# Setup reordered around the keys, two passes of the attention output joined into one, and a weight split moved to GpSimd, in a gated cross-attention block

**Trace summary.** The page is one execution under the profiler, slowest core; times in us unless marked ns, Lnnn a source line. Parts: engine busy times, 40 slices in busy tenths (PEclk is TensorE's granted clock), DMA queues, the critical chain, the costliest instruction groups (busy, mean ns, idle before and its releaser), DMA issues.

```text
span 356.2 us, 5269 instructions
## 1 busy us (share of the span) xinstructions
PE 326.3 (92%) x2016; PEld 291.1 (82%) x2016; DVE 230.4 (65%) x512; ACT 163.9 (46%) x330; POOL 104.2 (29%) x99
## 2 busy tenths in 40 slices
PE   0499928999999999999899999999999999999995
PEld 0248826888899999999798889999999997887795
DVE  2847961645676887887798886566676564631760
ACT  3456752542545444544664743434347325630411
POOL 8230004000432445443325554322432522000121
PEclk9999996999999999999999999999999999999998
DMA  5990000005000000000000000000000015000011
GB/s 162 391 326 2 2 1 0 2 0 203 35 0 2 0 1 2 3 0 0 3 0 3 0 2 0 2 0 2 0 2 1 3 36 172 0 0 2 0 61 63
DMA packets 9652, 13.18 MB, mean 37 GB/s; under 512 B 955, under 2 KB 8537, under 8 KB 9561
## 3 DMA queue, kind: packets, MB, share of 16 engines
q1 hardware_dynamic: 9265, 12.81, 10.8%
q10 hardware_dynamic: 296, 0.01, 0.0%
q0 software_dynamic: 64, 0.01, 0.0%
HBM read 10.72 MB, written 2.10 MB: 36 GB/s over the span
## 4 chain that ended last, share of the span: by engine, by line
PE 75%; DVE 14%; ACT 5%; issue 2%; DMA 2%; POOL 2%; SPq 0%; POOLq 0%; DVEq 0%; ACTq 0%
PE ps L1348 20%; PE ps L1349 19%; PE ps L1350 19%; PE ps L1538 4%; PE ps L1488 4%; PE ps L1421 3%; DMA resid<-in_x_dram 2%; PE ps L1695 2%; DVE small L1021 1%; PE ps L1466 1%; DVE Wml L1161 1%; PE ps L1435 1%; DVE small L993 1%; DVE E L1049 1%; DVE small L1070 1%
## 5 line engine op out<-in xcount | busy, mean ns | idle before, releaser
L567 POOL TENSOR_TENSOR E<-E,small 128x1248 f32<-128x1248 f32 x16 | 36.4, 2275 | 54.5 <-DVE small L1058 54.5
L1348 PE MATMUL ps<-VWh,ph 128*128 128x256 f32 x160 | 46.7, 292 | 2.3 <-DVE pl L1096 2.1
L1350 PE MATMUL ps<-VWh,pl 128*128 128x256 f32 x160 | 45.2, 283 | 0.0
L1349 PE MATMUL ps<-VWl,ph 128*128 128x256 f32 x160 | 45.2, 283 | 0.0
L772 ACT ACTIVATE ph<-ps 128x512 fp32r<-128x512 f32 (+1 forms) x48 | 23.5, 524 | 46.8 <-PE ps L1538 46.8
L1348 PEld LDWEIGHTS ps<-VWh,ph 128*128 128x128 f32 x160 | 30.5, 190 | 4.8 <-issue 4.0
L1096 DVE TENSOR_TENSOR pl<-ps,ph 128x512 fp32r<-128x512 f32 (+1 forms) x48 | 27.1, 592 | 10.9 <-ACT ph L772 10.9
L1348 PE MATMUL ps<-Ah,xnh 128*128 128x390 f32 (+1 forms) x96 | 33.9, 354 | 0.0
L1349 PE MATMUL ps<-Al,xnh 128*128 128x390 f32 (+1 forms) x96 | 33.8, 352 | 0.0
L1350 PE MATMUL ps<-Ah,xnl 128*128 128x390 f32 (+1 forms) x96 | 33.8, 352 | 0.0
L1348 PE MATMUL ps<-Wqh,xnh 128*128 128x512 f32 x64 | 27.6, 431 | 6.5 <-DVE xf L1016 6.4
(11 more groups left out here) (192 smaller groups left out, 820.8 us busy)
## 6 DMA issues: line engine op xcount, KB each, us to landing
resid<-in_x_dram SPq DMA_DIRECT2D x4, 512.0 KB, 7.9
Wkv_s<-in_L_xattn_Wkv_dram SPq DMA_DIRECT2D x2, 1024.0 KB, 9.5
out_dram<-yo SPq DMA_DIRECT2D x3, 512.0 KB, 4.3
wq_raw<-in_L_xattn_Wq_dram SPq DMA_DIRECT2D x1, 1024.0 KB, 9.5
wqT<-in_L_xattn_WqT_dram SPq DMA_DIRECT2D x1, 1024.0 KB, 14.4
Wo_s<-in_L_xattn_Wo_dram SPq DMA_DIRECT2D x1, 1024.0 KB, 15.8
wp_raw<-in_L_ffn_Wp_dram SPq DMA_DIRECT2D x1, 1024.0 KB, 5.8
wm_raw<-in_L_ffn_Wm_dram SPq DMA_DIRECT2D x1, 1024.0 KB, 7.9
```

What stands on the lines that cost most here:

```text
L567: pool.tensor_tensor(E[:, t % 2, 0:PACK].rearrange("p (h j) -> p h j", h=HEADS), E[:, t % 2, 0:PACK].rearrange("p (h j) -> p h j", h=HEADS ...
L1348: pe.matmul(dst, lh, rh, start=first, stop=False)
L1349: pe.matmul(dst, lh, rl, start=False, stop=False)
L1350: return pe.matmul(dst, ll, rh, start=False, stop=last)
```

**Old kernel.**

- time, median of 3: 357.89 us (357.85 to 358.18)
- profiled execution: its own time, its span: 358.0 us, 356.2 us
- mean granted TensorE clock: 0.988 of full
- TensorE (PE) busy: 326.3 us (92%)
- VectorE (DVE) busy: 230.4 us (65%)
- ScalarE (ACT) busy: 163.9 us (46%)
- GpSimd (POOL) busy: 104.2 us (29%)
- chain that ended last, by engine: PE 75%, DVE 14%, ACT 5%, DMA 2%, POOL 2%, issue 2%

**Computes.**

```python
def attention(x, context, ...):
    xn = layer_norm(x, ln_in_g, ln_in_b)
    cn = layer_norm(context, ln_ctx_g, ln_ctx_b)
    q = xn @ Wq
    k, v = jnp.split(cn @ Wkv, 2, axis=-1)
    # heads split; the null key and value appended
    q = l2_normalize(q) * q_scale
    k = l2_normalize(k) * k_scale
    attn = softmax(einsum('bhid,bhkd->bhik', q, k) * 8.0)
    out = einsum('bhik,bhkd->bhid', attn, v)      # heads joined again
    return layer_norm(out @ Wo, ln_out_g, ln_out_b)

def ffn_pass(xc, Wm, Wp, ...):                    # first pass: the first 1024 of 3072 hidden columns
    h = relu(einsum('btc,fc->btf', xc, Wm) * active)
    x_new = einsum('btf,cf->btc', h, Wp)
    ...                                            # top-k of a small network of the mean of x_new

x = x + tanh(g_xattn) * attention(layernorm(x), ctx, ...)
x = x + tanh(g_ffn) * ffn(layernorm(x), Wm, Wp, Wc1, Wc2)
```

**Patch.**

- Setup: the context gets a norm chain of its own on VectorE (`context_norm`), ahead of that of x; its scaled copies move from VectorE to ScalarE. On TensorE `keys` come ahead of `turn_x`, and jobs of `wq_times_keys` and `values_times_wo` are put in another order among `queries` and `turn_x`, with other PSUM banks. GpSimd clears VB in four pieces, after the first norm of x.
- VW holds high and low halves side by side. `attend` multiplies the high probabilities by both in one matmul of 512 columns and the low probabilities by the high half in one of 256. The bank's two halves are summed in two steps: ScalarE copies one to `ob`, VectorE adds the other (`add_halves`).
- The split Wm goes where the first chunks of x were; its high half is made earlier (tiles 4 and 6), its low half by GpSimd in quarters instead of VectorE. The low halves of the hidden tiles take the place it had.
- At the end a few projections and one hidden tile stand in another order, and the last waits on the stores come after the flag's branch.

```diff
         VWB = KT * D * 4
-        VWh = [place(f"VWh{b}", [P, KT, D], F32R, o_vw + 2 * VWB * b) for b in range(B)]
-        VWl = [place(f"VWl{b}", [P, KT, D], F32R, o_vw + 2 * VWB * b + VWB) for b in range(B)]
+        VW = [place(f"VW{b}", [P, KT, 2, D], F32R, o_vw + 2 * VWB * b) for b in range(B)]
+        VWh, VWl = ([VW[b][:, :, a, :] for b in range(B)] for a in range(2))
         top[0] += 2 * VWB * B
...
-        Wmh = place("Wmh", [P, DK, ITER], F32R, o_a)
-        Wml = place("Wml", [P, DK, ITER], F32R, o_a + DK * ITER * 4)
-        assert 2 * DK * ITER * 4 <= 2 * AB
+        Wmh = place("Wmh", [P, DK, ITER], F32R, o_xn)
+        Wml = place("Wml", [P, DK, ITER], F32R, o_xn + DK * ITER * 4)
+        assert 2 * DK * ITER * 4 <= QC * XN
         Wph = place("Wph", [P, FT, D], F32R, o_wq)
...
         hh_a = place("hh_a", [P, FT, CW], F32R, o_vw)
-        hl_a = place("hl_a", [P, FT, CW], F32R, o_xn)
+        hl_a = place("hl_a", [P, FT, CW], F32R, o_a)
         hh_b = place("hh_b", [P, FT, CW], F32R, o_a + 2 * AB)
         hl_b = place("hl_b", [P, FT, CW], F32R, o_vw + 2 * VWB)
-        assert HW <= 2 * AB and HW <= QC * XN and HW + DK * CW * 4 <= 2 * VWB
+        assert HW <= 2 * AB and HW + DK * CW * 4 <= 2 * VWB
         hh = [hh_a, hh_a, hh_b, hh_a]
...
         VWJ = [(b, m) for b in range(B) for m in range(0, KT, 2)]
-        VW_BANK = [(2, 3, 7, 5)[n % 4] for n in range(len(VWJ))]
-        QP = [(0, 1), (2, 3), (2, 3), (0, 1), (2, 3)] + [(0, 1)] * (TILES - 5)
+        VW_BANK = [(2, 3)[n % 2] for n in range(len(VWJ))]
+        QP = [(0, 1), (2, 3), (2, 3)] + [(0, 1)] * (TILES - 3)
         KTB = ((6, 4), (0, 1))
         KBK = ((5, 6), (2, 3))
-        XB = (4, 7, 2, 3, 6, 1, 1, 1)
+        XB = (4, 7, 0, 1, 6, 1, 1, 1)
...
                 sp.dma_start(ot[c][:, k0:k1, :], yo[:, c % 2, k0:k1, :]).then_inc(done, 16)
-            sp.wait_ge(y_last, 16)
-            for c in range(CH):
-                sp.wait_ge(y_out[c], 16)
             sp.wait_ge(flag_ready, 1)
...
                 sp.nop()
+            sp.wait_ge(y_last, 16)
+            for c in range(CH):
+                sp.wait_ge(y_out[c], 16)
...
             pool.memset(KB[:, :, :, :], 0.0).then_inc(zeroed, 1)
-            pool.memset(VB[:, :, :, :], 0.0).then_inc(zeroed, 1)
+            pool.wait_ge(nbx_ready, 1)
+            for i in range(0, PAIRS, 2):
+                pool.memset(VB[:, i:i + 2, :, :], 0.0).then_inc(zeroed, 1)
...
+            def quarters(n):
+                return [slice(n // 4 * i, n // 4 * i + n // 4) for i in range(4)]
+            def wm_low(h):
+                pool.wait_ge(wm_hi, h + 1)
+                pool.wait_ge(pe_scores, 3 * (6 + 2 * h))
+                for w in quarters(ITER):
+                    pool.tensor_tensor(Wml[:, h, w], wm_raw[:, h, w], Wmh[:, h, w].bitcast(F32),
+                                       ALU.subtract).then_inc(wm_lo, 1)
             def wp_low(h):
                 pool.wait_ge(wp_hi, h + 1)
-                pool.tensor_tensor(Wpl[:, 4 * h:4 * h + 4, :], wp_raw[:, 4 * h:4 * h + 4, :],
-                                   Wph[:, 4 * h:4 * h + 4, :].bitcast(F32), ALU.subtract).then_inc(wp_lo, 1)
+                for j in range(4 * h, 4 * h + 4):
+                    pool.tensor_tensor(Wpl[:, j, :], wp_raw[:, j, :], Wph[:, j, :].bitcast(F32),
+                                       ALU.subtract).then_inc(wp_lo, 1)
...
                 normalise(t)
+                if t in (6, 7):
+                    wm_low(t - 6)
                 if t in (9, 10):
...
-            def first_z(g):
+            def first_z(g, k0=0, k1=CT):
...
                     act.wait_ge(pe_xT, 2)
-                for t in range(CT * g, CT * g + CT):
+                for t in range(CT * g + k0, CT * g + k1):
                     act.activation(z[:, t % CT, :], resid[:, t, :], ACT.Identity, scale=rs_x[:, t:t + 1],
                                    bias=nb_x[:, t:t + 1]).then_inc(z_first, 1)
+            def context():
+                act.wait_ge(nbc_ready, 1)
+                for b in range(B):
+                    act.activation(cz[:, b, :], cx[:, b, :], ACT.Identity, scale=rs_all[0:J, b:b + 1],
+                                   bias=nb_all[0:J, b:b + 1]).then_inc(cz_ready, 1)
+            def context_turned():
+                act.wait_ge(qk_ready, 1)
+                act.wait_ge(pe_czT, 1)
+                for k in range(DK):
+                    act.activation(cT[:, k, :], ps[:, 5, B * J * k:B * J * k + B * J], ACT.Identity,
+                                   scale=cx_gb[:, 0, k:k + 1], bias=cx_gb[:, 1, k:k + 1]).then_inc(cT_ready, 1)
...
                 i0, n = VG[g]
-                act.wait_ge(zeroed, 2)
+                act.wait_ge(zeroed, 1 + PAIRS // 2)
                 act.wait_ge(pe_v, g + 1)
...
                 act.wait_ge(pe_vw, s + 1)
-                act.activation(ob[:, s % 2, :], ps[:, BV, 0:D], ACT.Copy).then_inc(o_copied, 1)
+                act.activation(ob[:, s % 2, :], ps[:, BV, D:2 * D], ACT.Copy).then_inc(o_copied, 1)
...
                 act.wait_ge(wm_in, 32)
-                act.wait_ge(pe_scores, 3 * TPB)
+                act.wait_ge(pe_scores, 3 * 4)
                 act.activation(Wmh[:, h, :], wm_raw[:, h, :], ACT.Copy).then_inc(wm_hi, 1)
...
+            context()
+            context_turned()
             first_z(0)
...
             squares(2)
-            first_z(1)
             for n in range(3):
                 a_high(n)
+            first_z(1, 0, 2)
             squares(3)
+            a_high(3)
+            values_out(0)
+            first_z(1, 2, 4)
+            for n in range(4, 7):
+                a_high(n)
+            values_out(1)
+            a_high(7)
+            xn_high(2)
+            a_high(8)
+            values_out(2)
+            query_norms(0)
+            a_high(9)
+            xn_high(3)
+            a_high(10)
+            a_high(11)
             for n in range(3, 6):
-                a_high(n)
-            query_norms(0)
-            xn_high(2)
-            xn_high(3)
+                values_out(n)
             squares(4)
-            for n in range(6, 12):
-                a_high(n)
+            values_out(6)
+            values_out(7)
             squares(5)
             norm_x(4)
-            for n in range(len(VWJ)):
-                values_out(n)
+            values_out(8)
+            values_out(9)
             squares(6)
...
                 exps(t)
+                if t in (7, 8):
+                    ffn_in(0, 2 * t - 14, 2 * t - 12)
                 if t in TURN:
...
                     hidden_high(n + 1)
-                if t == 8:
-                    ffn_in(0)
+                if t in (4, 6):
+                    wm_high(t // 2 - 2)
                 attention_out(t - 1)
...
                     xc_high(0)
-                if t == 7:
-                    wm_high(0)
-                    wm_high(1)
                 if t == 9:
...
                 hidden_high(2 * FT + j)
+            hidden_high(2 * FT + 6)
             xc_high(3)
-            for j in range(6, FT):
-                hidden_high(2 * FT + j)
+            hidden_high(2 * FT + 7)
             for j in range(FT):
...
-            def variances_in(b0, n, ctx):
-                if ctx:
-                    put(dve.tensor_scalar(vr_x[0:J, 0, 0:B], mv_x[0:J, 0:B, 1], LN_EPS, None, ALU.add))
+            def variances_in(b0, n):
                 do(dve.tensor_scalar(vr_x[:, 0, b0:b0 + n], mv_x[:, b0:b0 + n, 1], 1.0 + LN_EPS, LN_EPS * LN_EPS,
...
-            def first_norm():
-                dve.memset(vr_x[:, :, 0:B], 1.0).then_inc(filled, 1)
-                dve.memset(mv_x[:, 0:B, :], 0.0).then_inc(filled, 1)
-                dve.wait_ge(filled, 2)
+            def context_norm():
                 dve.wait_ge(ctx_dma, 16)
                 for b in range(B):
-                    put(dve.bn_stats(st_x[0:J, b, :], cx[:, b, :]))
+                    (put if b < B - 1 else do)(dve.bn_stats(st_x[0:J, b, :], cx[:, b, :]))
+                for b in range(B):
+                    (put if b < B - 1 else do)(dve.bn_aggr(mv_x[0:J, b, :], st_x[0:J, b, :]))
+                do(dve.tensor_scalar(vr_x[0:J, 0, 0:B], mv_x[0:J, 0:B, 1], LN_EPS, None, ALU.add))
+                rsqrt(dve, do, rs_all[0:J, 0:B], vr_x[0:J, 0, 0:B], vr_x[0:J, 1, 0:B])
+                dve.scalar_tensor_tensor(nb_all[0:J, 0:B], mv_x[0:J, 0:B, 0], -1.0, rs_all[0:J, 0:B],
+                                         ALU.mult, ALU.mult).then_inc(nbc_ready, 1)
+            def first_stats(k0, k1):
                 dve.wait_ge(x_in[0], 16)
-                for k in range(CT):
-                    (put if k < CT - 1 else do)(dve.bn_stats(st_x[:, B + k, :], resid[:, k, :]))
-                for b in range(B):
-                    put(dve.bn_aggr(mv_x[0:J, b, :], st_x[0:J, b, :]))
+                for k in range(k0, k1):
+                    put(dve.bn_stats(st_x[:, B + k, :], resid[:, k, :]))
+            def first_norm():
```

(152 more changed lines are left out.)

**Effect.** Faster: a run takes 4.7% less time than it did.

The changed kernel takes 341.19 us (median of 4, 340.73 to 341.81), the kernel before beside it 357.97 us. The ratio is 0.953, with a 95% interval of 0.9515 to 0.9548: 16.8 us less, where 341.5 us was forecast. The profiled execution of the changed kernel has a span of 339.4 us; TensorE was busy 321.6 us of it (95%), and the mean granted clock was 1.00 of full.

A forecast was written before the change was run, and what follows sets the result against it. TensorE was taken to bound the kernel; 4.5 + 7 + 2 + 1 + 1.5 + 0.5 = 16.5 us, from 357.89 us to about 341.5 us, range 336.5 to 348.

The forecast's parts named there:

- the order of the jobs: Setup, 40 to 60 us: jobs of Wo and Wq fill TensorE's idle 8.1 us, giving 7 us plus 2 us of clock.
- the earlier start: Setup: context's own norm chain and keys first take back 4.5 us of TensorE's 5.8 us wait.
- the joined pass: Loop: passes of 512 and 256 columns replace three of 256, about 0.01 us for each of 160, 1 us in all.
- Wm's low half on GpSimd: Loop, 175 to 200 us: TensorE idle 2.1 us while VectorE made this half; moving it should give back 1.5 us.
- the end: End of the kernel: reordered projections and stores, put at 0.5 us.
- The rival: Loop: summing halves holds the output bank and delays VectorE; TensorE waits 1.3 us in 16 tiles, 21 us: 362 us; slower 0.04.

The follow-up runs named there:

- three passes: Changed kernel with attention output again in three 256-column passes, one ScalarE copy, no VectorE additions: 342.29 us, then 341.54 us beside the changed kernel's 341.42 us.

**Why the prediction was right, and where its terms were off.**

The main cause of the 16.8 us is that TensorE, which bounds this kernel, no longer stands idle for 8.1 us in the middle of the setup and no longer runs at a lower clock after it, because work without a dependence on the waited-for tile (products of Wq with the keys and of Wo with the values) was put there. That reordering alone, on the kernel before, took the time from 358.18 to 347.69 us: 10.5 of the 16.8 us.

- Forecast for the order of the jobs: 7 us of idle time and 2 us of clock, 9 in all. It gave 10.5 us by the times and 96.31 - 84.99 = 11.3 us by the end of the setup (the first turned probabilities of tile 0), of which 0.9 us stood ahead of the jobs, in the first matmuls of the keys (4.78 against 5.66 us for the same eight). The idle time between 40 and 60 us fell from 8.1 to 0.6 us, so 7.5 us came back, and the passes after the gap from 5.5 us for twelve (the first 0.77, eleven of 0.43 us) to 2.8 us, so 2.7 us came back; that makes 10.2 us. Nearly all of the gap was filled, and I had kept too much back.
- Forecast for the earlier start: 4.5 us, because the keys were held up by a norm chain that context and x shared. With that start alone the kernel took 355.58 us against 358.18 us: 2.6 us. The keys did begin 4.6 us earlier. The step that failed is that this was carried on in full: 0.4 us was only a change of order, and at tile 2 VectorE's chain (scale the keys 2.35 us, sum the squares 1.23 us) and ScalarE's squares (1.03 us) became the last to end, so that TensorE waited 1.1 us there; 3.1 us were left where the gap ended. This term was 1.9 us too large. The shared norm chain was also not the whole of the first wait: a clear of VB by GpSimd stretched it by 0.8 us (last section).
- Forecast for the joined pass: 1 us (0.01 us times 160 is 1.6; by the difference of about 0.007 us that the spacing shows it is 1.1). The shorter block is there (0.35 for 0.36 us), and the twelve tiles before tile 6 and from tile 9 on are 0.4 us shorter together. But VectorE, which was taken to have slack since it was busy 20.22 of 25 us, is busy 87% of the time from tile 6 to tile 9 and has no slack at tile 6. There an addition of 0.42 us made TensorE wait longer: 1.3 us in all for the probabilities' low half against 0.5 us with three passes. On one chip the two forms took 341.42 and 341.54 us. An average of busy time over one stage was taken for the slack of another.
- Forecast for Wm's low half on GpSimd: 1.5 us, because VectorE made it while TensorE stood idle. Moving that half back to VectorE cost 0.9 us by the trace of tiles 6 to 9; the times (342.44 against 341.19 us, not in one comparison) do not settle it. Two things were left out of the forecast. GpSimd's new work held up three small VectorE instructions by 1.5 us in all (0.67, 0.66 and 0.66 us for 0.16 us each), and TensorE waits in tile 6 where it does not with the low half on VectorE. And in the kernel before VectorE had first stood idle 2.68 us for ScalarE's high half, ahead of TensorE's wait of 1.8 us for the probabilities; the change makes that half earlier. The whole group (low half moved, high half made earlier, the feed-forward input split over two tiles) is worth more: with three passes in both kernels these tiles took 202.48 - 163.30 = 39.18 us before and 37.25 us after, 1.9 us. How that divides between the earlier high half and the split input was not tried. The line of that wait in the kernel before:

```profile
170.95 1.23 DVE L1161 TENSOR_TENSOR Wml<-wm_raw,Wmh 128x1024 fp32r<-128x1024 f32 x1 [2.68 <-ACT Wmh L802]
```

- Forecast for the end: 0.5 us. By the traces it is 1.3 us. A wait of 0.62 us for the last feed-forward input is gone, since one more hidden tile stands ahead of it, and from the start of ScalarE's last copies to the end of the span it is 356.2 - 352.25 = 3.95 us before and 339.4 - 336.02 = 3.38 us after, with the last waits on the stores behind the flag's branch. This was read from the traces; no run isolates it.
- The rival, that the sum of the halves would make TensorE wait 1.3 us in every tile (a figure that no row shows), did not come about. TensorE never waited for the output bank; VectorE's lateness, the other half of that mechanism, cost 0.5 us in three tiles together, a fortieth of the 21 us.

So the mechanism was right for more than half of the gain, but that the total came out so close, 341.5 us forecast and 341.19 us measured, was luck, since the errors of the terms cancelled: the start was 1.9 us and the joined pass 1 us too large, the jobs about 1.5 us and the end 0.8 us too small.

On the clock the trace shows this: after 6.4 us without a matmul the passes of 512 columns took 0.43 us and not 0.23 us, and from 54 to 60 us the granted clock was 0.50 of full, the lower of the two levels, 1.2 GHz; with the gap filled the whole window from 40 to 60 us reads 1.00.

```profile
54.00:60.00 6.00, 4.81 (x11) 3.80 (x12) 0.99 (x2) 0.63 (x1) 3.09 (x3) 0.50 0.00 0
```

The length of the last wait does not decide this alone. With the start alone changed the clock read 0.64 from 44 to 46 us, behind a wait of 2.1 us, and 0.50 from 46 to 58 us; with the order of the jobs alone changed it fell behind a wait of 1.8 us in the loop, where the same wait in the kernel before left it at 1.00, and the loop took 0.9 us more. The Trainium skill, TensorE: Matmul & The Clock Gate, section "HAM oscillation — how this bites in real kernels", describes a kernel whose matmuls wait for data again and again: each wait slows the array down, and the next matmuls start at the slower clock. The traces here, with one such gap, agree: 2.7 us beside the 7.5 us of idle time.

**What to carry to other kernels.**

When the engine that bounds a kernel waits for a chain on other engines, look for jobs later in its own list that don't need the chain's result: filling an 8.1 us gap gave back 10.2 us, the slower clock behind it included. Starting a stage earlier is worth only what the second-longest chain leaves of it (2.6 of 4.6 us here), so read what that chain is before counting the gain. Slack must be read in the tiles where an engine is busiest, not as an average; work of 0.4 us a tile that cost nothing in twelve tiles was not free in the three between them. And work that is moved to GpSimd is not out of VectorE's way for that: look at what VectorE does beside it.

**What the runs showed of the hardware that was not expected.**

A clear of VB by GpSimd held up small VectorE instructions. In the kernel before, the clear ran from 5.02 us on for 5.61 us, and an instruction of 77 x 2 elements that started at 9.70 us ended with it, after 0.96 us:

```profile
5.02 5.61 POOL L556 MEMSET VB<- 128x6592 f32 x1
```

```profile
9.70 0.96 DVE L963 TENSOR_SCALAR small<-small 77x2 f32<-77x2 f32 x1
```

In the changed kernel the same operation, with the clear put off, took 0.17 us:

```profile
5.26 0.17 DVE L1014 TENSOR_SCALAR small<-small 77x2 f32<-77x2 f32 x1
```

With the order of the jobs alone changed, where the clear stands as before, the same operation took 1.02 us and again ended with it (10.67 and 10.64 us). The statistics of x, 1.41 us for four while the clear ran (0.74 us for two without it), were not slowed. No run moves the clear alone, so its share of the gain of the start is not measured. The Trainium skill, SBUF — State Buffer, section "SBUF: two separate sides", says that GpSimd and some VectorE instructions share a pair of ports of which one of them holds the whole for the length of its instruction. The trace agrees, 0.96 for 0.17 us, with the end at the end of the clear (10.66 and 10.63 us). The same is seen beside GpSimd's subtractions for Wm: three VectorE instructions of 128 x 2 elements took 0.67, 0.66 and 0.66 us and not 0.16 us. It is seen in the kernel before too, where VectorE's two equal instructions for Wm's low half took 1.23 us alone and 3.06 us beside a GpSimd instruction of 2.28 us.

The first eight matmuls of the keys varied from one execution to the next, while those that came after did not. In the eight profiled executions of this study they took 5.66, 5.59, 5.03, 4.78, 6.55, 6.21, 5.90 and 5.92 us, single ones up to 1.1 us instead of 0.59 us, and the next eight 3.60 us. The granted clock of that window reads 1.00 all the same; the cause stays open. This moved the end of the setup by up to 0.9 us between two traces of otherwise like kernels, which is as much as the smaller effects above. Kernels that differ by 1 us should be timed side by side before their difference is explained.
